# Attention with two fp32r parts, two heads in two row halves and half-query units

## The edit

q and k are split into two fp32r parts instead of three bf16 parts, so that three products lie on 48 rows and the maximum on two more (50 of 64 rows). Two heads stand in rows 0 to 63, two in rows 64 to 127, and products of the two halves alternate. A unit is one half of the queries of a quad (16 units of 8 steps); its maxima are 16 rows of 1,024 keys, each one VectorE reduction over two banks with the sign turned, and go straight into `neg_max`. Three banks hold scores (exponentials of two and one bank in turn), two pairs of banks hold maxima, transposed maxima and generated weights. Maxima run 23 items ahead of the steps. Everything in attention is unrolled. `v_aug` holds the values of all heads, with 17 columns each. The prologue is ordered anew: statistics on 128 columns, loads on a second queue, low parts on VectorE for the first batch, ternary and other small work on GpSimd behind it. The stages behind attention are kept, but for buffers that lie elsewhere.

The diff, cut to its core:

```diff
-ROWS = 6 * HD
-MROWS = ROWS + 3
+ROWS = 3 * HD
+MROWS = ROWS + 2
 SCALE = (HEADS / D) ** 0.5
-STEPS = 2 * KT
-MAXTILES = JH * KT * 2
-RING = 3
+UNITS = 2 * QUADS
+STEPS = UNITS * KT
+RING = 2
+PSLOTS = 9
+UROWS = 16
+LEAD = 23
 UCOLS = (2 * KD * HID + NJ * D) // QUADS
 HGROUPS = 16
 GW = 4 * CH
 MAGIC = 12582912.0
 AG, AB, AA, FG, FB, FA, NRM, LIN = range(8)
 V_OUTB, V_W, V_B, V_LINB, V_BU, V_BD = range(6)
-Q_PARTS, K_PARTS = (0, 1, 2, 0, 1, 0), (0, 0, 0, 1, 1, 2)
+Q_PARTS, K_PARTS = (0, 1, 0), (0, 0, 1)
+HEAD_AT = ((1, 0), (0, 0), (0, 1), (1, 1))
+HYP_HOST = tuple(1 + n * 13 // HGROUPS for n in range(HGROUPS))
...
+def max_items():
+    items = []
+    for u in range(UNITS):
+        groups = [n for n in range(HGROUPS) if HYP_HOST[n] == u]
+        for row in range(UROWS):
+            items.append(("row", u, row))
+            if row == 0 and u:
+                items.append(("turn", u - 1))
+            for n, after in zip(groups, (7, 12)):
+                if row == after:
+                    items.append(("hyp", n))
+    items.append(("turn", UNITS - 1))
+    return items
+def windows(items):
+    out, at = [items[:LEAD]], LEAD
+    for g in range(STEPS):
+        start, rows = at, 0
+        while at < len(items) and (rows < 2 or items[at][0] != "row"):
+            rows += items[at][0] == "row"
+            at += 1
+        out.append(items[start:at])
+    assert at == len(items)
     return out


...
+        ST_BANK, AV_BANK, MAX_BANK = 0, 3, 4
+        STACK_INC, PARTS_INC = 16 * 2 * 2 * len(Q_PARTS), 16 * 2
...
+        def max_free(n):
+            kind, u = items[n - 2][0], items[n - 2][1]
+            if kind == "row":
+                return max_done, UROWS * u + items[n - 2][2] + 1
+            if kind == "turn":
+                return neg_split, 2 * u + 2
+            return hyp_out, u + 1
+        def score_slot(m):
+            return m % PSLOTS
+        def exp_group(m):
+            return 2 * (m // 3) + (m % 3 == 2)
+        def neg_column(row):
+            t, p, x = row % 2, row // 2 % 2, row // 4
+            return 8 * t + 4 * p + x


...
+                def load_neg(u):
+                    quad, c = u // 2, u % 2
+                    sp.wait_ge(neg_split, 2 * u + 2)
+                    for t in range(2):
+                        for part in range(2):
+                            row = 64 * t + ROWS + part
+                            sp.dma_start(
+                                q_st[row:row + 1, quad % RING, 2 * c * CH:2 * (c + 1) * CH].bitcast(
+                                    F32),
+                                max_parts[8 * t:8 * t + 8, part].bitcast(F32)).then_inc(
+                                neg_loaded, 16)
...
+                for u in range(UNITS):
+                    if u:
+                        store_av(u - 1)
+                    if u % 2 == 0 and 2 <= u <= 2 * (QUADS - 2):
+                        sp.wait_ge(st_ready, 4 * KT * u)
+                        load_stack(u // 2 + 1)
+                    hosted = [n for n in range(HGROUPS) if HYP_HOST[n] == u + 1]
+                    for n in hosted:
+                        store_group(n)
+                    if u % 2 == 1 and u >= 3:
+                        store_denominators((u - 3) // 2)
+                    if u + 1 < UNITS:
+                        load_neg(u + 1)
+                    for n in hosted:
+                        if n + 2 < HGROUPS:
+                            load_group(n + 2)
+                    if 1 <= u < QUADS:
+                        load_unit(u)
+                    if u % 2 == 0 and u >= 2:
+                        load_denominators((u - 2) // 2)
+                    if u == HYP_HOST[HGROUPS - 1]:
+                        load_generated()
+                        sp.wait_ge(den_stored, 16 * JH * NQ)
+                        load_chunk(0)
...
-                def exponentials(i, s):
-                    g = i * STEPS + s
-                    act.wait_ge(av_done, g + 1)
-                    for pair in range(2):
-                        act.wait_ge(st_ready, 2 * g + pair + 1)
-                        nc.scalar.activation(probs[:, s % 2, 2 * pair:2 * pair + 2, :],
-                                             ps[:, ST_BANK + 2 * pair:ST_BANK + 2 * pair + 2, :],
-                                             ACT.Exp, scale=SCALE).then_inc(exp_done, 1)
...
+                def exponentials(m, n):
+                    slot, bank = score_slot(m), ST_BANK + m % 3
+                    if m + n > PSLOTS:
+                        act.wait_ge(av_done, (m + n - 1 - PSLOTS) // JH + 1)
+                    act.wait_ge(st_ready, m + n)
+                    nc.scalar.activation(probs[:, slot:slot + n, :], ps[:, bank:bank + n, :],
+                                         ACT.Exp, scale=SCALE).then_inc(exp_done, 1)
...
-                def maxima(quad, n0, n1):
-                    for n in range(n0, n1):
-                        dve.wait_ge(max_ready, quad * MAXTILES + n + 1)
-                        nc.vector.reduce_max(tile_max[:, n:n + 1], ps[:, max_bank(quad, n), :],
-                                             AX.X).then_inc(max_done, 1)
...
+                def maximum(n, u, row):
+                    bank, col = MAX_BANK + 2 * (n % 2), neg_column(row)
+                    dve.wait_ge(max_ready, UROWS * u + row + 1)
+                    nc.vector.tensor_reduce(neg_max[:, u % 2, col:col + 1],
+                                            ps[:, bank:bank + 2, :].rearrange("p h x -> p (h x)"),
+                                            axis=AX.X, op=ALU.max,
+                                            negate=True).then_inc(max_done, 1)
...
+                def split_maxima(n, u):
+                    turned = ps[0:32, MAX_BANK + 2 * (n % 2), 0:P]
+                    dve.wait_ge(neg_t_ready, u + 1)
+                    if u:
+                        dve.wait_ge(neg_loaded, 64 * u)
+                    nc.vector.tensor_copy(max_parts[:, 0], turned).then_inc(neg_split, 1)
+                    dve.wait_ge(neg_split, 2 * u + 1)
+                    nc.vector.tensor_tensor(max_parts[:, 1], turned, max_parts[:, 0].bitcast(F32),
+                                            ALU.subtract).then_inc(neg_split, 1)
...
+                def max_row(n, u, row, half):
+                    quad, c, t, p = u // 2, u % 2, row % 2, row // 2 % 2
+                    slot, at = quad % RING, (2 * c + p) * CH + (row // 4) * P
+                    if half == 0:
+                        if c == 0 and row == 0:
+                            pe.wait_ge(stack_loaded[slot], STACK_INC * (quad // 2 + 1))
+                        if n == 0:
+                            pe.wait_ge(xn1_done, NCH)
+                            pe.wait_ge(tern_step, 1)
+                        elif n == 1:
+                            pe.wait_ge(qk_lo, 8)
+                        else:
+                            pe.wait_ge(*max_free(n))
+                    to = slice(64 * t, 64 * t + ROWS)
+                    last = nc.tensor.matmul(
+                        ps[:, MAX_BANK + 2 * (n % 2) + half, :], q_st[to, slot, at:at + P],
+                        k_st[to, slot, (2 * half + p) * CH:(2 * half + p + 1) * CH],
+                        start=True, stop=True)
+                    if half == 1:
+                        last.then_inc(max_ready, 1)
+                def turn_maxima(n, u):
+                    pe.wait_ge(max_done, UROWS * (u + 1))
+                    pe.wait_ge(*max_free(n))
+                    nc.tensor.transpose(ps[:, MAX_BANK + 2 * (n % 2), 0:P], neg_max[:, u % 2],
+                                        ident32[:]).then_inc(neg_t_ready, 1)
...
+                def score(m):
+                    g, head = m // JH, m % JH
+                    u, kt = g // KT, g % KT
+                    t, p = HEAD_AT[head]
+                    slot = u // 2 % RING
+                    if m >= 3:
+                        pe.wait_ge(exp_done, exp_group(m - 3) + 1)
                     else:
...
+                        pe.wait_ge(v_copied, 5 + m)
+                    if m % (JH * KT) == 0:
+                        pe.wait_ge(neg_loaded, 64 * (u + 1))
+                    to = slice(64 * t, 64 * t + MROWS)
+                    at = (2 * (u % 2) + p) * CH
+                    key = (2 * (kt // 4) + p) * CH + (kt % 4) * P
+                    nc.tensor.matmul(ps[:, ST_BANK + m % 3, :],
+                                     k_st[to, slot, key:key + P],
+                                     q_st[to, slot, at:at + CH], start=True,
+                                     stop=True).then_inc(st_ready, 1)
...
+                def values(g):
+                    u, kt = g // KT, g % KT
+                    quad = u // 2
+                    pe.wait_ge(exp_done, exp_group(JH * g + JH - 1) + 1)
...
+                    for j in range(JH):
                         last = nc.tensor.matmul(
...
+                            ps[32 * j:32 * j + HD + 1, AV_BANK, :],
```

(215 more changed lines are left out.)

886 lines of the change are left out of this document (329 added, 557 removed).

## What the kernel has to compute

```python
def _attention(x, W_q, W_k, W_v, W_o):
    ...
    scale = sqrt(N_HEADS / dm)
    ...
    q = split(x @ W_q.T)
    k = split(x @ W_k.T)
    v = split(x @ W_v.T)
    attn = jax.nn.softmax(scale * jnp.einsum('bnqd,bnkd->bnqk', q, k), axis=-1)
    o = jnp.einsum('bnqk,bnkd->bnqd', attn, v)
    o = o.transpose(0, 2, 1, 3).reshape(b, l, dm)
    return o @ W_o.T
```

## Baseline

| what | before |
|---|---|
| median time, us | 885.29 |
| profiled execution: span, us | 882.3 |
| TensorE matmul busy | 788.9 us (89%) |
| VectorE busy | 629.7 us (71%) |
| ScalarE busy | 484.5 us (55%) |
| GpSimd busy | 141.4 us (16%) |
| chain that ended last, by engine | PE 68%, DVE 14%, ACT 7%, issue 5%, DMA 2% |

### Its profile

The page is one execution under the profiler, slowest core; times in us unless marked ns, Lnnn a source line. Parts: engine busy times, 40 slices in busy tenths (PEclk is TensorE's granted clock), DMA queues, the critical chain, the costliest instruction groups (busy, mean ns, idle before and its releaser), DMA issues.

```text
span 882.3 us, 14176 instructions
## 1 busy us (share of the span) xinstructions
PE 788.9 (89%) x4562; PEld 400.5 (45%) x4562; DVE 629.7 (71%) x953; ACT 484.5 (55%) x583; POOL 141.4 (16%) x108
## 2 busy tenths in 40 slices
PE   5839979999999999999999988989999789887885
PEld 3626212323333233333322223777777567565773
DVE  4757986888888888888888233556566765878863
ACT  3524005666666666666666786455556564546552
POOL 3544920010100101001010100741202001100010
PEclk9969658999999999999999998999999999989996
DMA  6273393162542536235203313221000000000001
GB/s 217 72 143 111 69 216 81 55 98 69 113 95 74 83 111 96 70 97 110 73 9 83 108 21 104 61 72 48 1 1 1 0 1 1 25 0 1 25 1 48
DMA packets 43062, 58.72 MB, mean 67 GB/s; under 512 B 23952, under 2 KB 31504, under 8 KB 39248
## 3 DMA queue, kind: packets, MB, share of 16 engines
q1 hardware_dynamic: 43024, 58.23, 27.3%
HBM read 44.77 MB, written 13.24 MB: 66 GB/s over the span
## 4 chain that ended last, share of the span: by engine, by line
PE 68%; DVE 14%; ACT 7%; issue 5%; DMA 2%; POOL 2%; SPq 1%; ACTq 0%; DVEq 0%
PE ps L1468 14%; PE ps L1426 14%; PE ps L1443 11%; PE ps L291 8%; PE ps L292 8%; PE ps L293 8%; DVE tile_max L1096 3%; DVE std L1184 2%; ACT probs L831 2%; PE ps L1481 2%; DVE amax L1254 1%; DVE ht L1268 1%; PE ps L1549 1%; DMA k_st<-d_qk 1%; DVE xn L1038 1%
## 5 line engine op out<-in xcount | busy, mean ns | idle before, releaser
L1096 DVE TENSOR_REDUCE tile_max<-ps 128x1 f32<-128x512 f32 x512 | 337.4, 688 | 66.7 <-PE ps L1426 64.6
L831 ACT ACTIVATE probs<-ps 128x1024 f32<-128x1024 f32 x256 | 250.4, 1023 | 182.2 <-PE ps L1443 181.6
L1426 PE MATMUL ps<-k_st,q_st 96*128 (+1 forms) x512 | 203.3, 409 | 12.5 <-DVE tile_max L1096 7.6
L1443 PE MATMUL ps<-q_st,k_st 99*128 (+1 forms) x512 | 154.6, 387 | 8.6 <-ACT probs L831 7.3
L1468 PE MATMUL ps<-probs,v_aug 128*32 128x256 f32 (+1 forms) x1792 | 156.4, 427 | 0.4 <-ACT probs L831 0.4
L1426 PEld LDWEIGHTS ps<-k_st,q_st 96*128 (+1 forms) x512 | 47.2, 97 | 174.4 <-issue 101.8
L1443 PEld LDWEIGHTS ps<-q_st,k_st 99*128 (+1 forms) x512 | 47.4, 99 | 79.0 <-issue 21.4
L1468 PEld LDWEIGHTS ps<-probs,v_aug 128*32 128x32 f32 x1792 | 37.1, 109 | 69.1 <-issue 56.0
L731 POOL COPY v_aug<-v_all 128x128 f32 (+1 forms) x16 | 5.9, 398 | 349.7 <-PE ps L1468 349.4
L291 PE MATMUL ps<-up_hi,n_hi 128*128 128x512 f32 x128 | 55.7, 435 | 4.1 <-DVE ht L1244 4.0
L291 PE MATMUL ps<-n_hi,ffn_hi 128*128 128x512 f32 x128 | 54.2, 423 | 0.8 <-issue 0.8
(11 more groups left out here) (170 smaller groups left out, 1102.0 us busy)
## 6 DMA issues: line engine op xcount, KB each, us to landing
hyp_w<-in_hyp SPq DMA_DIRECT2D x16, 1024.0 KB, 4.9
d_qk<-parts SPq DMA_DIRECT2D x16, 384.0 KB, 2.6
q_st<-d_qk SPq DMA_DIRECT2D x48, 128.0 KB, 4.3
k_st<-d_qk SPq DMA_DIRECT2D x48, 128.0 KB, 7.4
unit_raw<-in_ffn SPq DMA_DIRECT2D x8, 384.0 KB, 3.3
x_t<-in_x SPq DMA_DIRECT2D x4, 512.0 KB, 7.7
d_o<-av_sb SPq DMA_DIRECT2D x64, 32.0 KB
d_r<-den_inv SPq DMA_DIRECT2D x32, 64.0 KB, 1.8
```

The lines of the kernel that those rows point to most:

```text
L831: nc.scalar.activation(probs[:, s % 2, 2 * pair:2 * pair + 2, :], ps[:, ST_BANK + 2 * pair:ST_BANK + 2 * pair + 2, :], ACT.Exp, scale=SCAL ...
L1096: nc.vector.reduce_max(tile_max[:, n:n + 1], ps[:, max_bank(quad, n), :], AX.X).then_inc(max_done, 1)
L1426: nc.tensor.matmul(ps[:, max_bank(quad, n), :], stack(q_st, slot, ROWS, j * S + qt_ * P, P), stack(k_st, slot, ROWS, j * S + half * CH, CH ...
L1443: last = nc.tensor.matmul(ps[:, ST_BANK + j, :], stack(k_st, slot, MROWS, j * S + kt * P, P), stack(q_st, slot, MROWS, j * S + c * CH, CH) ...
```

## On the chip

Run time went up by 6.4%.

The kernel after takes 945.19 us as the median of four runs (938.09 to 952.27), the kernel before 885.9 us (883.27 to 887.4). The ratio is 1.064, with a 95% interval of 1.0565 to 1.0716: slower, where a gain of 77 us had been forecast. The profiled execution after has a span of 936.2 us.

The account below looks back on a forecast made before the run. TensorE was taken to bound attention, VectorE close behind. Steps of 352 us, waits of 30 and a close of 10 made about 390 us; with the prologue, 885 - 26 - 50 = 809 us; predicted 808, range 772 to 846.

Parts of the forecast that it names:

- Attention was put at 390 us: Attention: 352 us of steps, 30 us of load waits and 10 us for the close, against 416 us before.
- the prologue was to give 50 us: Prologue: the first exponential waits for one unit's maxima instead of 64 maxima, second stack and ternary weights; 50 us earlier.
- the cost of a step of attention: Attention step, four heads and one key tile: engines at 2.2 to 2.9 us, taken as 2.75 us, 352 us for 128.
- the sum: Whole kernel: 885 us before, less 26 us in attention and 50 us in the prologue, 809 us; later stages unchanged.
- the 26 us that attention was to gain: Attention: about 390 us against 416 us before, entering the kernel's total as minus 26 us.
- An fp32r product costs no more than a bf16 one: TensorE in attention: 512 columns pass in 0.23 us; eight products and values take 2.9 us, somewhat less with overlap.
- A maximum over 1,024 elements: VectorE in attention: 688 ns plus a third of 1,540 ns, 1.20 us each, so 2.4 us per step.
- Exponentials of two banks and of one: ScalarE in attention: alternating exponentials of 1.03 us and an estimated 0.6 us, about 2.2 us per step of four.
- A new wait for the load of the maxima: Unit starts in attention: splitting and loading maxima shows some 2 us at each of 15 units, 30 us.
- The first exponential at 82 us: End of the prologue: first exponential near 82 us instead of 131 us, after one unit's maxima between projections.
- The way to the other side: Attention: three short rings and load add up, step 3.4 us, unit stall 4 us, kernel 900 us; slower given 0.05.

## Afterwards

### Why the prediction was wrong

The forecast was 808 us (772 to 846); the kernel took 945. Attention was put at 390 us and took 500, and the prologue was to give 50 us and gave 38.

**The main cause.** The step that failed is the cost of a step of attention: it was taken from how long each engine is busy in it, and what the engines wait for each other over three score banks got no term. The change groups three score banks into an exponential of two banks and one of one bank. An exponential of two banks that spans the value products of a step frees its banks late, and the next score waits for it: a step takes up to 3.33 us where 2.66 is enough. With the exponentials taken one bank at a time, and nothing else changed, the kernel took 895.2 us in place of 945.2 (0.9995 of the kernel before in place of 1.064). Most of this gain is the steps themselves: in eight units that kept the full clock with no load to wait for, single exponentials took 2.8 us per unit less on average, which over 16 units makes some 45 us (an estimate). The second loss is of nearly the same size: the scores of each half-query unit wait about 2.1 us for their maxima to be loaded, and TensorE's clock falls to half behind most of these waits. With that wait alone removed in 11 of 15 units (they used maxima loaded earlier, and a smaller scale), the kernel took 899.0 us. Both together gave 847.8 us, a gain of 97 us beside 50 and 46 singly; by the ratios to the kernel before it is 95 us beside 57 and 44, so the two add up to within some 6 us. They ate the prologue's gain of 38 us and 59 us more.

With both undone the kernel is still 40 us above the forecast: 29 us in attention (419 us against 390) and 12 us in a later first exponential. A unit in the middle then takes 23.8 us, where eight steps of 2.66 us are 21.3; the other 2.5 us go to the turn of the maxima and to a group of generated weights, for which the sum had no term. So the 26 us that attention was to gain showed in no run: it took 413.4 us before and 418.9 us with both undone.

Point by point:

- *An fp32r product costs no more than a bf16 one, and eight of them with the values take 2.9 us or, as the two row halves overlap, somewhat less.* Right: with both losses undone they took 2.66 us. The timeline of the kernel after (start us, us, then the instruction) shows a maximum product and a score, in different row halves, starting together:

```profile
266.67 0.49 PE L1480 MATMUL ps<-k_st,q_st 48*128 48x512 f32 x1
266.68 0.50 PE L1518 MATMUL ps<-q_st,k_st 50*128 50x512 f32 x1
267.01 0.39 PE L1480 MATMUL ps<-k_st,q_st 48*128 48x512 f32 x1
```

  The Trainium skill lists on the page "TensorEngine Tiling (Array Packing)", section "Available Configurations", two tiles of 64 rows by 128 columns, and the trace agrees, with starts 0.01 us apart. In the section "PSUM Bottleneck" of that page the Trainium skill warns that tiling speeds up TensorE but not the emptying of PSUM; the trace agrees here too, with the chain of a step running through ScalarE's exponentials of 1.03 us.
- *A maximum over 1,024 elements takes 1.20 us.* Right: 1,222 ns.
- *Exponentials of two banks and of one take 1.03 and 0.6 us, so ScalarE needs 2.2 us per step.* The durations were right (1.02 and 0.60 us), and the conclusion drawn from them, that no engine's wait for another lengthens a step, was the step that failed: "All three engines then lie at 2.2 to 2.9 us, in order and over short rings, so I take 2.75 us". That takes busy time for what a step costs. With three banks for scores, an exponential of two banks holds two thirds of the ring, and TensorE, in the order of the program, has value products of 0.98 us between filling one of them and the other. At the full clock a step was 3.1 us on average (two of 3.33 for one of 2.65), some 46 us over the 2.75 in 128 steps (an estimate), and singly freed banks brought it to 2.66, though they make ScalarE busier.
- *A new wait for the load of the maxima, 2 us in each of 15 units, 30 us.* Right in size: 29.2 us in 14 waits. Wrong in effect: the forecast had nothing for the clock. Behind 9 of the 14 waits the clock fell to half within 2.1 us. Units 3, 9 and 12, in which the clock held, took 27.3 us, and units 1 to 13 on average 30.7; but without the wait, at the full clock, units in their place took 25.95 us and others up to 27.6, so the difference holds more than the clock. In the eight middle units that kept the clock when the wait was removed, the kernel after took 248.9 us against 213.0, 4.5 us more per unit; 2.1 us of it is the wait, and about 2.4 us are left to the half clock, some 31 us over 13 units (an estimate). Filling the wait with products that nobody needs gave back 21 us with the two-bank grouping (19 by the ratios) and 29 us with single exponentials (16 by the ratios), though the scores started only 0.1 us earlier; that part of the loss is shown to be the clock's. The half clock is a second term that was missing in the sum.
- *The first exponential at 82 us.* It came at 93.7. The chain of the kernel after has x landing late (9.95 us, 4.67 before; that more is in flight at once is likely the reason, but no run took it apart), the first stack landing at 59.6 us, and then 34 us of maxima and projections in turn:

```profile
0.73 9.95 DMA x_t<-in_x
...
50.51 9.14 DMA k_st<-d_qk
...
93.84 0.93 ACT probs L926
```

- *The way to the other side: the rings and the load add up, a step takes 3.4 us, each unit stalls 4 us, 900 us.* The direction was right, the working was not. Its own terms (128 x 3.4, 15 x 4 and 10 us) make 505 us of attention and, by the forecast's sum, 885 + 89 - 50 = 924 us, not 900. That this attention lies near the measured 500 is luck: a step was 3.1 us and the stall 2.1 us at the full clock, and the half clock, which it left out, made up the rest.

What stays open: in the run without the wait the clock fell once more, in units 8 and 9, with no load to wait for, so the load is not the only gap that can bring the clock down. The fall came at 344 us, behind waits of 0.7 us for exponentials and one of 0.44 us in a step that also makes generated weights; with single exponentials as well, no unit from 4 to 13 lost the clock. Which of these gaps did it was not tested. The last two units are long in every variant (27 to 34 us); there the products of the next layer begin, and this was not taken apart. Whether the maxima could be made early enough to need no wait, by a larger lead, was not tried, and neither were four score banks.

### What to carry to other kernels

Busy time per step of each engine bounds a step from below only; with a ring of few banks, follow one bank through fill, use and release, in the order in which the in-order engine fills it. Freeing a small ring in smaller pieces can be worth more than the fixed cost that a larger instruction saves: here ScalarE got busier and the kernel 50 us shorter. And a wait of 2 us on TensorE is to be priced with the clock behind it, which here cost about as much again as the wait; a few products into a bank that is overwritten anyway can show this in one run.

### What the runs showed of the hardware

TensorE's granted clock fell to half, 1.2 of 2.4 GHz, behind 9 of 14 waits of 2.1 us, 0.6 to 2.1 us after their end, in a kernel whose TensorE was busy for 21.84 of the 27.3 us of a unit at full clock; with it value products took 1.84 us in place of 0.98. In the stretch shown from 426.0 to 442.9 us the mean of 0.64 means half clock for 72% of 16.9 us, some 12 us. In the kernel before, with TensorE busy for 315 of the 320 us from 160 to 480, it stayed at 1.00. The Trainium skill tells, on the page "TensorE: Matmul & The Clock Gate", section "A second HAM failure mode: psum-queue depth-cycling", of a kernel whose small gaps between banks made the clock swing between half and full. The trace here agrees only in part: with the gaps at the three banks alone, the load's wait gone, eight of the ten units from 4 to 13 kept the full clock; with single exponentials as well, all ten did.

Loads of an fp32r operand of 48 or 50 rows took 184 ns of TensorE's weight path at the full clock, a bf16 operand of 96 or 99 rows 96 to 98 ns before; with the halves in turn this stayed hidden.
